# Combine weights of the first expert group: PE transposes instead of a DMA from SBUF, and match_replace instead of a one-hot sum

## The chip, the core and the metric

The kernel runs on one core of a Trainium2 chip. The core has TensorE (PE, matrix products), VectorE (DVE), ScalarE (ACT), GpSimd (POOL) and SyncE (SP, which here only issues DMAs). Each runs its own list of instructions in order and waits for the others by semaphores. The metric is the time of one execution in microseconds (us), lower is better.

## What is computed

Two blocks, each an attention and a feed-forward part added to x by a tanh gate. The part that matters here is the first feed-forward part, a mixture of 32 experts over 1024 tokens. Its router makes one weight per token and expert, `combine`, which scales the hidden activations of the experts:

```python
logits = x @ gate_weight.T
probs = softmax(logits)
top_vals, top_idx = top_k(probs, 8)
renorm = top_vals / clip(sum(top_vals), 1e-12)
cum = cumsum(renorm)
num_keep = minimum(sum(cum < 0.8) + 1, 8)
active = arange(8)[None, :] < num_keep[:, None]
rw = top_vals * active
rw = rw / clip(sum(rw), 1e-12)
combine = sum(one_hot(top_idx, 32) * rw[..., None], axis=1)      # tokens x experts
...
gu = x @ w_gu.T; g, u = split(gu, 2)
out += (silu(g) * u) @ w_d.T * ce[:, None]                        # ce: one expert's column of combine
```

Everything is float32. Most products are made of three products of rounded halves (`three`, lines 278 to 280): high and low parts of both operands, with names that end in hi and lo.

## The kernel before

Tokens lie in 8 tiles of 128. The experts run in 8 groups of 4; a group's 4 x 96 hidden units are cut into 3 parts of 128 rows (4 experts x 32 units), so that the loop has 24 steps. A step makes gate and up products for two halves of 512 tokens (`gate_up`, banks 4 to 7), Silu on ScalarE (`activate`), the product with the combine weights CE and then with up on VectorE (`hidden`), the high half on ScalarE (`hidden_high`), the low half on VectorE (`hidden_low`) and the down products (`down_half`, accumulated in banks 0 to 3). TensorE makes the gate and up products of step it+1 ahead of the down products of step it. The first step's gate and up products and four products with zeros, which open banks 0 to 3, stand ahead of the loop.

CE is a tile of 128 partitions x 8 groups x 1024 tokens: for group m, partition 32 e + j holds the weight of expert 4 m + e, the same for all 32 values of j. VectorE makes `comb` (tokens on partitions) with a one-hot compare against `idxf`, TensorE transposes it (L1294), ScalarE copies it to `combT`, 32 experts on partitions by 1024 tokens (L671). Then SP issues two DMAs: one makes group 0 of CE out of partitions 0 to 3 of combT, each repeated 32 times (L360), and one stores combT to DRAM (L361). The other seven groups are loaded from DRAM, one per group, ahead of that group's expert weights (L366, L351), once the store has landed.

Beside the router run the keys of the later attention: TensorE makes 32 tiles of 128x512 in banks 4 to 7 (`key_tiles`), ScalarE drains them to `kraw` (`keys_out`, semaphore `keys_out_ok`), GpSimd squares them and VectorE sums the squares (`key_sums`). Sixteen of them, chunks 2 and 3, stand between the logits and the transposes of comb. ScalarE then splits the first two expert tiles (L653, `whi`), and GpSimd makes their low parts (L463, `wlo`).

An engine's list is fixed in the code; a semaphore wait stops all that is behind it on that engine. `step` and `settle` make VectorE wait for its own writes.

Of the kernel before, what the change touches and what calls it, by code (L numbers as in the profile page):

```python
# [54 lines left out]
def flamingo(nc, x_d, ctxn_d, ctxT_d, w0_d, cols_d, tailg_d, tailu_d, gates_d, gw_d, moe_d,  # L55
             wq_d, wk_d, wv_d, wo_d, wff_d, w2t_d, out_d, comb_d):
    ctx = ExitStack()
    with ctx:
# [76 lines left out]
        eq = place("eq", [P, TILES, EXPERTS, TOPK], at=phat)  # L135
# [3 lines left out]
        iota32 = place("iota32", [P, EXPERTS], at=o + 2048)  # L139
        iota8 = place("iota8", [P, TOPK], at=o + 2176)  # L140
        keep8 = place("keep8", E8, at=o + 2304)
        top8 = place("top8", E8, at=o + 2560)
        idx8 = place("idx8", E8, U32, at=o + 2816)
        idxf = place("idxf", E8, at=o + 3072)
# [5 lines left out]
        combT = place("combT", [EXPERTS, TOK], at=o + 4608)  # L150
        CE = place("CE", [P, GROUPS, TOK], at=phat)
# [88 lines left out]
        eq_made = sem("eq_made"); eq_weighted = sem("eq_weighted"); comb_ok = sem("comb_ok")  # L240
# [90 lines left out]
        def _(sp):  # L331
# [28 lines left out]
            sp.dma_start(CE[:, 0, :], combT[0:GROUP, :].unsqueeze(1).broadcast_to([GROUP, 32, TOK])).then_inc(ce_ld, 16)  # L360
# [61 lines left out]
        def _(pool):  # L422
# [159 lines left out]
        def _(s):  # L582
# [47 lines left out]
            xt_high(1, (2, 3), 1)  # L630
            s.wait_ge(lg_sub, 1)
# [35 lines left out]
            for t in range(2):  # L667
                split_high(t, t, 0, False)
# [124 lines left out]
        def _(v):  # L793
# [108 lines left out]
            step(V.memset(iota32[:], 1.0))  # L902
            settle()
            step(V.memset(keep8[:, :, 0:1], 0.0))
            step(V.tensor_tensor_scan(iota32[:], iota32[:], iota32[:], -1.0, ALU.mult, ALU.add))
# [11 lines left out]
            for tt in range(TILES):  # L917
                step(V.max_index(idx8[:, tt, :], top8[:, tt, :], lg[:, tt, :]))
# [3 lines left out]
            step(V.tensor_copy(idxf[:], idx8[:]))  # L922
# [9 lines left out]
            step(V.tensor_scalar(cum8[:], cum8[:], THRESHOLD, None, ALU.is_lt))  # L932
            settle()
            step(V.tensor_reduce(s8[:], cum8[:], AX.X, ALU.add))
            settle()
            step(V.tensor_scalar(s8[:], s8[:], 1.0, float(TOPK), ALU.add, ALU.min))
            settle()

            step(V.tensor_tensor(cum8[:], iota32[:, 0:TOPK].unsqueeze(1).broadcast_to(E8), bc(s8[:], E8), ALU.is_lt))
            settle()  # L940
            step(V.tensor_tensor(rw8[:], top8[:], cum8[:], ALU.mult))
            settle()
# [6 lines left out]
            step(V.tensor_tensor(rw8[:], rw8[:], bc(r8[:], E8), ALU.mult))  # L949
            settle()  # L950

            full = [P, TILES, EXPERTS, TOPK]
            V.tensor_tensor(eq[:], idxf[:].unsqueeze(2).broadcast_to(full),
                            iota32[:].unsqueeze(1).unsqueeze(3).broadcast_to(full), ALU.is_equal).then_inc(eq_made, 1)
            v.wait_ge(eq_made, 1)

            def weigh(t0, t1):

# [611 lines left out]
```

## Time and profile before

| what | value |
|---|---|
| median of 3 timed runs | 615.75 us (615.37 to 616.52) |
| span of the profiled execution | 617.4 us |
| time of the profiled execution beside its span | not given |
| busy in the span | PE 567.5, DVE 457.7, POOL 315.0, ACT 314.8 us |
| mean granted TensorE clock | 0.975 of full |

The span goes from the first to the last instruction of one profiled execution. In the views below, times are us from the start of the span, durations us unless marked ns; an entry in brackets is the time in which the engine was idle before the instruction, and what ended it. Matmuls overlap, so their durations don't add up; the distance between starts is what one costs. The granted clock is 1.00 at 2.4 GHz and 0.50 at 1.2 GHz.

### The profile page before, as it was taken

The page shows a single profiled execution, that of the slowest core. Times are in us where ns is not written, and L with a number is a line of the kernel's source. Part 1 is how long each engine was busy: PE and PEld are TensorE (multiplying, and loading weights), DVE is VectorE, ACT ScalarE, POOL GpSimd, SP SyncE. Part 2 cuts the span into 40 slices and gives each one's busy share as a digit, 9 for nine tenths or more (in the row PEclk, how much of TensorE's full clock was granted, in tenths as well). Part 3 has the DMA queues.
Part 4 walks back from the last instruction along what each step waited for, and adds up shares of the span by engine and source line. Part 5 has one row for each costly group of instructions (what it writes and reads, how often), then busy time and mean ns, then how long its engine had stood idle before and what let it go on. Part 6 is the DMA issues. An engine that isn't in the chain of part 4 may idle for free.

```text
span 617.4 us, 10242 instructions
## 1 busy us (share of the span) xinstructions
PE 567.5 (92%) x3105; PEld 477.5 (77%) x3108; DVE 457.7 (74%) x906; ACT 314.8 (51%) x691; POOL 315.0 (51%) x308
## 2 busy tenths in 40 slices
PE   6998719999999999997799999989999999988996
PEld 4697508888888888886688888878888888877875
DVE  2868317887887888767778888898888888974634
ACT  3747203333333333335567777767666666573332
POOL 4443405665665675523566666665577777730000
PEclk9998769999999999999999999999999999999999
DMA  7600125212122121000112222211111111110002
GB/s 239 256 1 1 23 29 151 58 67 84 51 85 75 61 85 51 0 0 10 42 46 77 71 75 76 76 38 53 52 51 51 51 51 51 45 36 18 0 1 68
DMA packets 24985, 36.34 MB, mean 59 GB/s; under 512 B 3104, under 2 KB 20064, under 8 KB 24704
## 3 DMA queue, kind: packets, MB, share of 16 engines
q1 hardware_dynamic: 24960, 36.03, 18.6%
q8 instruction: 13, 0.21, 0.1%
q14 instruction: 12, 0.10, 0.0%
HBM read 25.93 MB, written 1.18 MB: 44 GB/s over the span
## 4 chain that ended last, share of the span: by engine, by line
PE 81%; DVE 7%; DMA 5%; ACT 3%; issue 2%; SPq 1%; POOL 0%; DVEq 0%; ACTq 0%
PE bank L278 23%; PE bank L280 23%; PE bank L279 23%; PE bank L1391 5%; DMA CE<-combT 4%; PE bank L1365 2%; PE bank L1348 2%; DMA x<-in_x 1%; PE bank L1221 1%; PE bank L1327 1%; PE bank L1321 1%; ACT kraw L603 1%; ACT A L611 1%; PE bank L1247 1%; DVE eq L960 1%
## 5 line engine op out<-in xcount | busy, mean ns | idle before, releaser
L711 ACT ACTIVATE Pm<-bank,nbias,qsc 128x256 f32<-128x256 f32 x128 | 72.5, 584 | 59.2 <-DVE nbias L1059 59.2
L647 ACT ACTIVATE hidhi<-hid 128x512 fp32r<-128x512 f32 x48 | 30.4, 633 | 136.3 <-DVE hid L979 129.8
L532 POOL TENSOR_TENSOR Pm<-Pm,prec 128x512 f32<-128x512 f32 x64 | 66.7, 1042 | 52.9 <-DVE prec L1064 52.9
L975 DVE TENSOR_TENSOR act<-act,CE 128x512 f32<-128x512 f32 x48 | 66.0, 1374 | 34.3 <-DMA CE<-combT 21.5
L278 PE MATMUL bank<-XThi,wlo 128*128 128x512 f32 x192 | 76.6, 399 | 14.8 <-DVE hid L979 14.8
L463 POOL TENSOR_TENSOR wlo<-wraw,whi 128x768 fp32r<-128x768 f32 x24 | 44.6, 1860 | 86.7 <-ACT whi L653 86.7
L279 PE MATMUL bank<-XThi,whi 128*128 128x512 f32 x192 | 76.1, 397 | 0.0
L280 PE MATMUL bank<-XTlo,whi 128*128 128x512 f32 x192 | 76.1, 396 | 0.0
L278 PEld LDWEIGHTS bank<-XThi,wlo 128*128 128x128 f32 x192 | 37.0, 193 | 23.1 <-DVE hid L979 15.3
L1055 DVE TENSOR_REDUCE smax<-bank 128x2 f32<-128x512 f32 x64 | 43.7, 683 | 11.1 <-PE bank L280 11.1
L526 POOL TENSOR_TENSOR qsc<-qss,mhalf 128x4 f32<-128x4 f32 x32 | 32.3, 1010 | 37.3 <-DVE qss L1051 37.3
L475 POOL TENSOR_TENSOR ksq<-kraw 128x512 f32 (+1 forms) x32 | 44.2, 1381 | 12.0 <-ACT kraw L603 4.8
L983 DVE TENSOR_TENSOR hidlo<-hid,hidhi 128x512 fp32r<-128x512 f32 x48 | 33.0, 688 | 15.9 <-ACT hidhi L647 15.9
L1391 PEld LDWEIGHTS bank<-ident,Pm 128*128 128x128 f32 x256 | 27.7, 141 | 22.0 <-issue 21.8
L1068 DVE TENSOR_TENSOR PTlo<-bank,PThi 128x512 fp32r<-128x512 f32 x64 | 40.9, 681 | 4.5 <-ACT PThi L716 4.5
L1391 PE MATMUL bank<-ident,Pm 128*128 128x128 f32 x256 | 34.5, 278 | 9.6 <-issue 5.2
L280 PEld LDWEIGHTS bank<-XTlo,whi 128*128 128x128 f32 x192 | 36.9, 192 | 7.9
L279 PEld LDWEIGHTS bank<-XThi,whi 128*128 128x128 f32 x192 | 36.9, 192 | 7.6
L508 POOL TENSOR_TENSOR kn<-kraw,rk 128x512 f32 (+1 forms) x32 | 33.7, 1053 | 14.8 <-PE bank L280 14.8
L278 PE MATMUL bank<-PThi,ctxlo 128*128 128x256 f32 x128 | 38.6, 302 | 1.0 <-DVE PTlo L1068 1.0
L278 PE MATMUL bank<-hidhi,wlo 128*128 128x512 f32 x96 | 37.7, 393 | 0.1
L278 PE MATMUL bank<-khi,qlo 128*128 128x256 f32 x128 | 37.1, 290 | 0.5 <-DVE klo L1040 0.5
(196 smaller groups left out, 1672.1 us busy)
## 6 DMA issues: line engine op xcount, KB each, us to landing
wraw<-in_moe SPq DMA_DIRECT2D x24, 384.0 KB, 3.1
wqraw<-in_wq SPq DMA_DIRECT2D x32, 128.0 KB, 2.2
phhi<-PHhi SPq DMA_DIRECT2D x32, 128.0 KB, 2.0
phlo<-PHlo SPq DMA_DIRECT2D x32, 128.0 KB, 2.1
CE<-combine SPq DMA_DIRECT2D x7, 512.0 KB
wo<-in_wo SPq DMA_DIRECT2D x1, 2048.0 KB, 13.8
wff<-in_wff SPq DMA_DIRECT2D x10, 192.0 KB, 2.6
x<-in_x SPq DMA_DIRECT2D x2, 512.0 KB, 5.8
```

The lines of the kernel that those rows point to most:

```text
L278: mm(out, wl_, mhi, start=start, stop=False, skip_group_check=True)
L279: mm(out, wh_, mhi, start=False, stop=False, skip_group_check=True)
L280: return mm(out, wh_, mlo, start=False, stop=stop, skip_group_check=True)
L463: nc.gpsimd.tensor_tensor(wlo[t][:], wraw[t][:], f32(whi[t][:]), ALU.subtract).then_inc(w_lo, 1)
L475: nc.gpsimd.tensor_tensor(ksq[:], kv, kv, ALU.mult).then_inc(k_squared, 1)
L508: nc.gpsimd.tensor_tensor(kn[:], kraw[:, H * HTILES:(H + 1) * HTILES, bass.ts(n, HD)], rk[:, H * HTILES:(H + 1) * HTILES, bass.ds(n, 1)].b ...
L532: nc.gpsimd.tensor_tensor(pm, pm, prec[par][:, b, :].unsqueeze(2).broadcast_to([P, 2, SEQ]), ALU.mult).then_inc(s_norm, 1)
L711: act_(Pm[par][:, b, i, :], bank[4 + b][:, tile_cols(i, SEQ)], ACT.Exp, bias=nbias[:, b, i:i + 1], scale=qsc[par][:, 2 * b + i:2 * b + i + ...
L975: V.tensor_tensor(act[h][:], act[h][:], CE[:, bass.ds(m, 1), tile_cols(h, HALF)].rearrange("p a b -> p (a b)"), ALU.mult).then_inc(weighte ...
L1055: V.tensor_reduce(smax[:, b, :], bank[4 + b][:].rearrange("p (i m) -> p i m", i=2), AX.X, ALU.max).then_inc(s_max, 1)
L1068: V.tensor_tensor(PTlo[:, b].rearrange("p a b -> p (a b)"), bank[6 + b][:], f32(PThi[:, b].rearrange("p a b -> p (a b)")), ALU.subtract).t ...
L1391: ins = tr(bank[6 + b][:, j * SEQ + i * P:j * SEQ + (i + 1) * P], Pm[par][:, b, i, tile_cols(j)], ident[:])
```

## The change

On VectorE the index search (`max_index`), the one-hot compare and the weighted sum over 32 x 8 go. Now `rw8` holds the kept values (0 for those not kept), `match_replace` writes to `left` a copy of the probabilities in which these values are replaced by 0, and the probabilities minus `left` are the kept ones in their places. They are scaled by the reciprocal of their sum twice: into `combR`, which holds the first four experts only, each repeated 32 times, and into `comb` for all experts. TensorE transposes combR into banks 0 and 3 and ScalarE copies these to group 0 of CE. combT, its store and the loads of groups 1 to 7 stay; the DMA of group 0 goes, and SP now issues group 1 outside the loop.

The first two weight splits move: on ScalarE ahead of the exponential of the router, on GpSimd from after to before the key squares of chunk 2. A one-column Silu stands between chunks 2 and 3 of the key drains, and the loop over these chunks on ScalarE is written out. VectorE's first group is written out ahead of its loop.

```diff
@@ sync
             sp.wait_ge(combT_out, 2)
-            sp.dma_start(CE[:, 0, :], combT[0:GROUP, :].unsqueeze(1).broadcast_to([GROUP, 32, TOK])).then_inc(ce_ld, 16)
             sp.dma_start(comb_d, combT[:]).then_inc(comb_st, 16)
             sp.wait_ge(comb_st, 16)
...
-            with sp.Fori(1, GROUPS) as m:
+            sp.wait_ge(ce0_out, 2)
+            load_combine(1)
+            for t in range(PARTS):
+                load_expert_tile(1, t, False)
+            with sp.Fori(2, GROUPS) as m:
                 apart(sp, ld_x[0], 16)
-                sp.wait_ge(ce_ld, 16 * m)
+                sp.wait_ge(ce_ld, 16 * (m - 1))
                 load_combine(m)
@@ gpsimd
             for c in range(4):
-                if c == 3:
-                    pool.wait_ge(eq_made, 1)
-                    nc.gpsimd.tensor_tensor(eq[:, TILES - 2:], eq[:, TILES - 2:],
-                                            rw8[:, TILES - 2:].unsqueeze(2).broadcast_to([P, 2, EXPERTS, TOPK]),
-                                            ALU.mult).then_inc(eq_weighted, 1)
+                if c == 2:
                     for t in range(2):
                         split_low(t, t)
@@ scalar
+            s.wait_ge(ctx_wk_lo, 5)
+            for t in range(2):
+                split_first(t)
             s.wait_ge(lg_sub, 1)
             act_(lg[:], lg[:], ACT.Exp).then_inc(lg_exp, 1)
-            with s.Fori(2, 4) as ck:
-                keys_out(ck, range(TILES), 4)
-
+            keys_out(2, range(TILES), 4)
+            act_(table_out[:], ones[:], ACT.Silu).then_inc(silu_early, 1)
+            keys_out(3, range(TILES), 4)
+            for h in range(2):
+                s.wait_ge(ce0_tr, h + 1)
+                act_(CE[:, 0, tile_cols(h, HALF)], bank[(0, 3)[h]][:], ACT.Copy).then_inc(ce0_out, 1)
...
-            for t in range(2):
-                split_high(t, t, 0, False)
@@ vector
-            step(V.tensor_scalar(cum8[:], cum8[:], THRESHOLD, None, ALU.is_lt))
...
-            step(V.tensor_tensor(rw8[:], top8[:], cum8[:], ALU.mult))
-            settle()
+            step(V.tensor_copy(rw8[:, :, 0:1], top8[:, :, 0:1]))
+            step(V.scalar_tensor_tensor(out=rw8[:, :, 1:TOPK], in0=cum8[:, :, 0:TOPK - 1], scalar=THRESHOLD,
+                                        in1=top8[:, :, 1:TOPK], op0=ALU.is_lt, op1=ALU.mult))
+            settle()
+            for tt in range(TILES):
+                step(V.match_replace(left[:, tt, :], rw8[:, tt, :], lg[:, tt, :], 0.0))
             step(V.tensor_reduce(s8[:], rw8[:], AX.X, ALU.add))
             settle()
             step(V.tensor_scalar(s8[:], s8[:], 1e-12, None, ALU.max))
+            step(V.tensor_tensor(left[:], lg[:], left[:], ALU.subtract))
             settle()
             step(V.reciprocal(r8[:], s8[:]))
             settle()
...
-            V.tensor_tensor(eq[:], idxf[:].unsqueeze(2).broadcast_to(full),
-                            iota32[:].unsqueeze(1).unsqueeze(3).broadcast_to(full), ALU.is_equal).then_inc(eq_made, 1)
...
+            full = [P, TILES, GROUP, 32]
+            V.tensor_tensor(combR[:], left[:, :, 0:GROUP].unsqueeze(3).broadcast_to(full),
+                            r8[:].unsqueeze(2).unsqueeze(3).broadcast_to(full), ALU.mult).then_inc(combR_ok, 1)
+            V.tensor_tensor(comb[:], left[:], bc(r8[:], [P, TILES, EXPERTS]), ALU.mult).then_inc(comb_ok, 1)
...
             def moe_vec(m, last=False):
-                v.wait_ge(ce_ld, 16 * (m + 1))
+                if isinstance(m, int) and m == 0:
+                    v.wait_ge(ce0_out, 2)
+                else:
+                    v.wait_ge(ce_ld, 16 * m)
@@ tensor
             pe.wait_ge(keys_out_ok, 32)
+            pe.wait_ge(combR_ok, 1)
             for hh in range(2):
-                pe.wait_ge(comb_ok, hh + 1)
+                for i in range(HTILES):
+                    ins = tr(bank[(0, 3)[hh]][:, tile_cols(i)], combR[:, hh * HTILES + i].rearrange("p a b -> p (a b)"), ident[:])
+                ins.then_inc(ce0_tr, 1)
+            pe.wait_ge(comb_ok, 1)
+            for hh in range(2):
                 for i in range(HTILES):
                     ins = tr(bank[1 + hh][0:EXPERTS, tile_cols(i)], comb[:, hh * HTILES + i, :], ident[:])
                 ins.then_inc(comb_tr, 1)
             gate_up(0, 0, 0, True)
             gate_up(0, 0, 1, True)
             pe.wait_ge(combT_out, 2)
+            pe.wait_ge(ce0_out, 2)
```

How the lists of three engines stand now is seen in three places. The line numbers of the changed kernel are some lines off those of before (L278 is L276 there, and so on). VectorE, before, from the eight maxima of the router to the one-hot compare:

```order
L915 MAX top_100<-lg 128x8 x7
L918 MAX_INDEX idx_101<-top_100,lg 128x8 [waits vec_own]
L918 MAX_INDEX idx_101<-top_100,lg 128x8 x7
L919 TENSOR_REDUCE s_106<-top_100 128x8
...
L941 TENSOR_TENSOR rw_105<-top_100,cum_104 128x64 [waits vec_own]
...
L949 TENSOR_TENSOR rw_105<-rw_105,r_107 128x64 [waits vec_own]
L953 TENSOR_TENSOR eq<-idxf,iota_97 128x2048 [waits vec_own]
```

VectorE in the changed kernel, from the scan over the renormalised values (L930) to its first product with CE:

```order
L930 SCALAR_TENSOR_TENSOR cum_99<-keep_96,ren_98 128x64 [waits vec_own]
L933 COPY rw_100<-top_97 128x8 [waits vec_own]
L934 SCALAR_TENSOR_TENSOR rw_100<-cum_99,top_97 128x8x7
L938 MATCH_REPLACE left<-rw_100,lg 128x32 [waits vec_own]
L938 MATCH_REPLACE left<-rw_100,lg 128x32 x7
L939 TENSOR_REDUCE s_101<-rw_100 128x8
L941 TENSOR_SCALAR s_101<-s_101 128x8 [waits vec_own]
L942 TENSOR_TENSOR left<-lg,left 128x256
L944 RECIPROCAL r_102<-s_101 128x8 [waits vec_own]
L947 TENSOR_TENSOR combR<-left,r_102 128x1024 [waits vec_own]
L949 TENSOR_TENSOR comb<-left,r_102 128x256
...
L955 TENSOR_TENSOR act_113<-act_113,CE 128x512 [waits silu,ce0_out]
```

The search and the compare are gone, combR stands ahead of comb, and the first product with CE waits for ScalarE's copies (ce0_out) instead of a DMA. ScalarE in the changed kernel, from the moved splits to the first Silu of the experts:

```order
L631 ACTIVATE whi_107<-wraw_122 128x768 [waits w_ld0,ctx_wk_lo]
L631 ACTIVATE whi_108<-wraw_123 128x768 [waits w_ld1]
L637 ACTIVATE lg<-lg 128x256 [waits lg_sub]
L600 ACTIVATE kraw<-bank 128x512 [waits keys_mm] x8
L639 ACT_TABLE_LOAD
L639 ACTIVATE table_out<-ones 128x1
L600 ACTIVATE kraw<-bank 128x512 [waits keys_mm] x8
L643 ACTIVATE CE<-bank 128x512 [waits ce0_tr] x2
L677 ACTIVATE combT<-bank 32x512 [waits comb_tr] x2
L649 ACTIVATE act_113<-bank 128x512 [waits gate_mm]
```

The two splits and the table load stood between the key drains and the first Silu before; two copies to CE are new. SP in the changed kernel, from the store of combT on:

```order
L358 DMA combine<-combT 32x1024 [waits combT_out]
L363 DMA CE<-combine 128x1x1024 [waits ce0_out,comb_st]
L349 DMA wraw_122<-in_moe 128x768 [waits w_lo,ld_x0]
L349 DMA wraw_123<-in_moe 128x768 [waits w_lo,ld_x0]
L349 DMA wraw_124<-in_moe 128x768 [waits w_lo,ld_x0]
```

The store is now the first of these transfers; before, CE<-combT stood ahead of it.

## Rows read from the trace of the kernel before

**Rows 1.** The page: its head, and the chain's shares by engine.

```profile
span 617.4 us, 10242 instructions
...
PE 81%; DVE 7%; DMA 5%; ACT 3%; issue 2%; SPq 1%; POOL 0%; DVEq 0%; ACTq 0%
```

**Rows 2.** The chain in order of time, 45 to 97 us: start, duration, what.

```profile
66.02 0.60 ACT combT L671
66.63 22.45 DMA CE<-combT
89.34 0.70 DVE act L975
```

**Rows 3.** Timeline of TensorE: start, duration, engine, line, operation, out<-in, tile, count.

```profile
35.56 1.03 PE L1247 MATMUL bank<-ident,xln 128*128 128x128 f32 x8
...
59.35 0.39 PE L280 MATMUL bank<-wklo,ctxThi 128*128 x1
...
65.64 0.78 PE L278 MATMUL bank<-XThi,wlo 128*128 128x512 f32 x1
...
90.88 0.80 PE L278 MATMUL bank<-XThi,wlo 128*128 128x512 f32 x1 [14.83 <-DVE hid L979]
...
95.52 0.39 PE L278 MATMUL bank<-XThi,wlo 128*128 128x512 f32 x1
...
98.25 0.39 PE L278 MATMUL bank<-hidhi,wlo 128*128 128x512 f32 x1
```

**Rows 4.** Timeline of VectorE, router.

```profile
48.14 0.43 DVE L900 TENSOR_TENSOR lg<-lg,s 128x256 f32<-128x256 f32 x1
...
49.81 1.09 DVE L912 TENSOR_TENSOR lg<-lg,r 128x256 f32<-128x256 f32 x1
...
51.89 0.18 DVE L918 FIND_INDEX8 idx<-top,lg 128x8 uint32<-128x32 f32 x1
...
53.02 0.19 DVE L918 FIND_INDEX8 idx<-top,lg 128x8 uint32<-128x32 f32 x1
...
54.16 0.29 DVE L929 TENSOR_TENSOR_SCAN cum<-keep,ren 128x64 f32<-128x64 f32 x1
...
58.97 1.22 DVE L960 TENSOR_TENSOR eq<-eq,rw 128x1024 f32<-128x1024 f32 x1
```

**Rows 5.** Timeline of GpSimd, the first two low parts.

```profile
61.29 4.01 POOL L463 TENSOR_TENSOR wlo<-wraw,whi 128x768 fp32r<-128x768 f32 x2
```

**Rows 6.** Timeline of ScalarE, at five places.

```profile
15.69 1.08 ACT L603 ACTIVATE kraw<-bank 128x512 f32<-128x512 f32 x2
...
51.00 9.46 ACT L603 ACTIVATE kraw<-bank 128x512 f32 x14 [0.35 <-PE bank L280]
...
102.10 0.83 ACT L653 ACTIVATE whi<-wraw 128x768 fp32r<-128x768 f32 x1
...
554.96 1.28 ACT L751 ACT_TABLE_LOAD   x1
556.25 0.20 ACT L751 ACTIVATE table_out<-ones 128x1 f32<-128x1 f32 x1
```

**Rows 7.** DMA issues, us to landing last; then the weight loads issued 89 to 93.

```profile
result<-x SPq DMA_DIRECT2D x4, 256.0 KB, 2.3
...
combine<-combT SPq DMA_DIRECT2D x1, 128.0 KB, 22.1
...
DMA to landing us min/median/max: 10.4/10.5/10.7
```

**Rows 8.** Stretches: window, length, busy of PE, PEld, DVE, ACT, POOL, clock, DMA.

```profile
61.60:65.00 3.40, 0.65 (x5) 0.34 (x6) 3.37 (x3) 0.92 (x2) 3.40 (x2) 0.86 0.02 5
65.00:70.50 5.50, 5.50 (x16) 4.25 (x17) 1.51 (x4) 2.47 (x3) 4.33 (x5) 0.50 0.20 31
...
306.00:310.00 4.00, 4.00 (x18) 3.31 (x17) 2.45 (x6) 1.26 (x5) 2.02 (x2) 0.57 0.30 98
```

More of the change, by code:

```diff
@@ L150, in flamingo @@
         combT = place("combT", [EXPERTS, TOK], at=o + 4608)
+        left = place("left", [P, TILES, EXPERTS], at=o + 8704)
+        combR = place("combR", [P, TILES, GROUP, 32], at=o + 9728)
         CE = place("CE", [P, GROUPS, TOK], at=phat)
@@ L239, in flamingo @@
         gate_split = sem("gate_split"); logits = sem("logits"); lg_sub = sem("lg_sub"); lg_exp = sem("lg_exp")
-        eq_made = sem("eq_made"); eq_weighted = sem("eq_weighted"); comb_ok = sem("comb_ok")
+        combR_ok = sem("combR_ok"); comb_ok = sem("comb_ok"); ce0_tr = sem("ce0_tr"); ce0_out = sem("ce0_out")
+        silu_early = sem("silu_early")
         comb_tr = sem("comb_tr"); combT_out = sem("combT_out"); comb_st = sem("comb_st"); ce_ld = sem("ce_ld")
@@ L630, in _, with split_first @@
             xt_high(1, (2, 3), 1)
+            def split_first(t):
+                s.wait_ge(w_ld[t], 16)
+                act_(whi[t][:], wraw[t][:], ACT.Copy).then_inc(w_hi, 1)
+            s.wait_ge(ctx_wk_lo, 5)
+            for t in range(2):
+                split_first(t)
             s.wait_ge(lg_sub, 1)
             act_(lg[:], lg[:], ACT.Exp).then_inc(lg_exp, 1)
-            with s.Fori(2, 4) as ck:
-                keys_out(ck, range(TILES), 4)
+            keys_out(2, range(TILES), 4)
[4 more added lines that the diff above has]
+                act_(CE[:, 0, tile_cols(h, HALF)], bank[(0, 3)[h]][:], ACT.Copy).then_inc(ce0_out, 1)
             def activate(n2, h, free):
@@ L916, in _ @@
             settle()
-            for tt in range(TILES):
-                step(V.max_index(idx8[:, tt, :], top8[:, tt, :], lg[:, tt, :]))
             step(V.tensor_reduce(s8[:], top8[:], AX.X, ALU.add))
@@ L921, in _ @@
             step(V.tensor_scalar(s8[:], s8[:], 1e-12, None, ALU.max))
-            step(V.tensor_copy(idxf[:], idx8[:]))
             settle()
@@ L948, in _ @@
             settle()
-            step(V.tensor_tensor(rw8[:], rw8[:], bc(r8[:], E8), ALU.mult))
-            settle()
-            full = [P, TILES, EXPERTS, TOPK]
-            V.tensor_tensor(eq[:], idxf[:].unsqueeze(2).broadcast_to(full),
-                            iota32[:].unsqueeze(1).unsqueeze(3).broadcast_to(full), ALU.is_equal).then_inc(eq_made, 1)
-            v.wait_ge(eq_made, 1)
-            def weigh(t0, t1):
-                t = slice(t0, t1)
-                return V.tensor_tensor(eq[:, t], eq[:, t],
-                                            rw8[:, t].unsqueeze(2).broadcast_to([P, t1 - t0, EXPERTS, TOPK]), ALU.mult)
-            step(weigh(0, HTILES))
-            settle()
-            V.tensor_reduce(comb[:, 0:HTILES], eq[:, 0:HTILES], AX.X, ALU.add).then_inc(comb_ok, 1)
-            step(weigh(HTILES, TILES - 2))
-            settle()
-            v.wait_ge(eq_weighted, 1)
-            V.tensor_reduce(comb[:, HTILES:TILES], eq[:, HTILES:TILES], AX.X, ALU.add).then_inc(comb_ok, 1)
+            full = [P, TILES, GROUP, 32]
+            V.tensor_tensor(combR[:], left[:, :, 0:GROUP].unsqueeze(3).broadcast_to(full),
+                            r8[:].unsqueeze(2).unsqueeze(3).broadcast_to(full), ALU.mult).then_inc(combR_ok, 1)
+            V.tensor_tensor(comb[:], left[:], bc(r8[:], [P, TILES, EXPERTS]), ALU.mult).then_inc(comb_ok, 1)
             def hidden(m, n2, h):
@@ L996, in _ @@
                 key_sums(0, c)
-            with v.Fori(0, GROUPS - 1) as m:
+            moe_vec(0)
+            with v.Fori(1, GROUPS - 1) as m:
                 moe_vec(m)
```

13 lines of the change are left out of this document (removed).

## The prediction

> **What bounds the kernel now.** I read the page first: the span is 617.4 us and the chain that ended last is TensorE for 81% of it, with DMA as the third engine at 5% [rows 1]. TensorE busy for most of a span is an average; what a change in one stage is worth shows where TensorE waits. So next the chain in order of time between 45 and 97 us, which is the passage from the router to the expert loop: VectorE makes the combine weights, ScalarE copies the transposed combT (ends 66.6), and then one transfer, CE<-combT, holds the chain for 22.45 us until VectorE's first act*CE at 89.34 [rows 2]. Then the timeline of TensorE. The last key product starts at 59.35, the first gate/up product at 65.64, and the products stop inside the third gate/up half until 90.88, with 14.83 us of idle put down to VectorE's hid, which itself had waited for CE [rows 3]. From 95.52 on products follow each other: twelve from 95.52 to 98.25, 0.2275 us each [rows 3]. So this passage holds two losses of TensorE: about 5.9 us between the key products and the first gate/up product, and the CE wait with the slow products around it.
>
> **What the change removes.** The transfer CE<-combT leaves the path. CE's group 0 is now made by VectorE (combR, each weight repeated 32 times), eight transposes of 128x128 on TensorE and two copies on ScalarE. Also gone: eight index searches, the compare over 128x2048, two products and two reductions on VectorE, and a product on GpSimd.
>
> **VectorE's new chain.** Up to the eight maxima it is as before; the index searches start at 51.89 and the last at 53.02, so seven pairs take 1.13 us, 0.161 a pair [rows 4]. The replaced steps begin where those began, about 51.8. From the last search to the end of the scan (54.16 + 0.29 = 54.45) it is 1.4 us, and these steps stay, less one cast [rows 4]. Then a copy and a masked product, 0.35 together (two of the steps of some 0.25 that make up that 1.4, overlapping). Eight match_replace follow. No row shows one; the nearest is the pair for an index search over the same 32 elements, 0.161, and the far one a 128x256 product at 0.43 [rows 4]; 1.3 us or at most 3.4. I take 1.3, as it is the same walk over the same tile with eight values. Then a reduction and a scalar step 0.45, a subtraction over 128x256 0.43, a reciprocal 0.25, and combR over 128x1024, for which the row of the eq product of the same size has 1.22 [rows 4]. Sum 1.4 + 0.35 + 1.3 + 0.45 + 0.43 + 0.25 + 1.22 = 5.4, so combR stands at 57.2. The moved GpSimd pair (wlo, 4.01 us for two [rows 5]) now runs beside the router's first steps. What that can cost is in [rows 4]: a 128x256 product of two SBUF operands takes 0.43 and another of the same form, which runs beside GpSimd, 1.09. One such instruction more is 0.7 us: combR at 57.9, comb 0.4 later.
>
> **ScalarE's new chain, which now decides.** TensorE's first transpose waits for keys_out_ok 32 as well as for combR. Before, fourteen drains of the keys take 9.46 us from 51.00 and end at 60.46 [rows 6], 0.68 each, TensorE's pace. The two whi splits that followed now stand ahead of the exponential, in a stretch where ScalarE was idle. Into the drains, after the 24th, goes a table load and a one-column Silu: 1.28 and 0.20 [rows 6]. The 24th ends at 60.46 - 8 x 0.68 = 55.0; the next drain begins at 56.5. Two drains in a row take 1.08, so one more costs 0.49 [rows 6]. Four banks are there, so TensorE's 29th tile, due at 56.9, waits for the 25th drain until 57.1; its last product ends some 0.2 later than 59.74, and ScalarE has caught up by the last drain: 60.75 instead of 60.46. Cover of 2.8 us over combR, so VectorE's chain is hidden; if match_replace took its upper price, it would still just be (60.0).
>
> The row shows the Silu beginning 0.01 us after the table load's end [rows 6]. The Trainium skill ("ScalarE: Activation LUTs", What ACT_TABLE_LOAD costs) states 1.283 us for the load, as the trace has it, and a drain of about 1.38 us besides, 2.66 for each switch. By that, as an estimate, TensorE would stand still for some 1.6 us and the sum would be 1.3 us worse. This row shows no such drain behind the load; with one row to look at I keep a longer switch as a rival.
>
> **From the drains to the loop.** Eight 128x128 transposes take 1.03 us [rows 3]; the eight for comb are narrower, but I give them the same. The first gate/up product begins at 60.8 + 2.0 = 62.8, against 65.64: **2.8 us** gained. The CE copies end about 62.5, while the Silu of the first half can't start before six products, 64.2. From there hid is ready at 66.4 and hidlo near 68, and TensorE asks for hidlo only after 36 products, at 71.8: no wait for VectorE is left.
> Before, 65.64 to 95.52 is 29.88 us [rows 3] and holds 42 products (24 gate/up, 6 and 6 of the third half, 6 of the first down) and four products with zeros. At the 0.2275 us of the rows behind 95.52 and 0.2 each for the four, which have 512 columns as well, that is 9.55 + 0.8 = 10.4. Gained: **19.5 us**. This contains the 14.83 us idle and the products at half clock on both sides of it.
>
> **Behind it.** The loop is bound by TensorE before and after, so what was gained stays if loads are in time. SP now stores comb, waits for its landing, then loads CE 1 and the weights of the next group. Before, the store is listed with 22.1 us, but it was issued right behind CE<-combT and landed with it; the nearest store, result<-x of twice the size, lands in 2.3 [rows 7]. At the rate of the removed transfer (512 KB in 22.4) it would be 5.6. I take 2.3: it reads 32 partitions, not 4. combT is done at about 63.9, so CE 1 is issued at 66.3, the weights at 67.2; two such loads landed 10.4 to 10.7 after issue [rows 7], now 77.9. ScalarE split them at 102.10 without a wait [rows 6]; on the new time scale that is 102.10 - 22.3 = 79.8. Cover 1.9 us.
> Past the loop nothing is touched.
>
> **Sum.** 617.4 - 2.8 - 19.5 = 595.1 for the profiled span. No time of that execution is given beside its span; the three timed runs have a median of 615.75, 1.65 below it. The gain is a stretch of idle time, so I move it over whole: 615.75 - 22.3 = 593.45.
>
> **Rivals.**
> 1. The clock stays low into the loop. The granted clock was 0.86 in 61.60 to 65.00, after the key products had ended and four small transposes had run, and then 0.50 in 65.00 to 70.50 [rows 8]: the lower of the two levels, 1.2 GHz, under dense products. If the pause of 1 us and the 2 us of transposes bring it down now as well, some 5 us of products run at half speed: +2.4, 595.9. For it: the old drop. Against: the pause there was 5.9 us long and mostly idle, the new one is half as long and mostly at work.
> 2. ScalarE's drains end later: if the switch costs the time of the load's row twice, the 25th drain begins at 57.8, the 29th tile at 58.4 instead of 56.9, and the last drain ends near 61.95, 1.2 later: 594.65. The skill's page named above has a switch of that kind. Against: in the one row the Silu follows at once.
> 3. The reload is late. At 5.6 us for the store the weights land at 81.2, +1.4: 594.9. If the listed 22.1 were the store's own, they land at 97.7, 18 us late, and the products restart at the low clock, +1.9: 613.3. Against: it shared its queue.
> 4. Slower than before: match_replace. It stands on VectorE ahead of combR, eight times, with 2.8 us of cover. Each 0.1 us over 0.161 costs 0.8; it shows from 0.51 us each, and the kernel is slower by more than 0.2% from 0.161 + (2.8 + 22.3 + 1.2) / 8 = 3.45 us each. At 4 us: 593.45 + 8 x 3.84 - 2.8 = 621.4. The rows of its kind, 0.16, speak against it.
> 5. The clock past the loop. In 306 to 310 it was 0.57 [rows 8], so 3.4 us at the lower level, 1.7 us of work. That stage pauses often; shifted by 22 us, the drop can fall away or another come: 591.75 or 595.15.
>
> **How the numbers follow.** Chances: forecast 0.60, rival 1 0.17, rival 2 0.06, rival 3 0.05 (0.01 of it the long form), rival 4 0.02, rival 5 0.10. The time is the forecast's, 593.4. Low end: rival 5's 591.75 and the transposes of comb at half of the price, 0.5, with the rest of rounding: 591.0. High end: rival 1 with rival 2, 597.1. 0.2% (1.2 us) is about what a measurement of this kernel can tell from no change. All cases but rival 4 end over 1.2 us faster: faster 0.97, same 0.01, slower 0.02.
>
> **What would show it.** No wait of VectorE for a DMA ahead of the first act*CE; the first transpose of combR released by ScalarE's last drain near 60.8, not by VectorE; combR's product done near 58; the first gate/up product near 62.8 and products without a gap up to the loop; granted clock 1.00 from 60 on; the store landing in 2 to 4 us; no wait of ScalarE for weights near 79.8. The prediction is wrong if TensorE pauses anywhere between 63 and 82, or if match_replace takes over 0.5 us.

## The result, and the profile after

The changed kernel takes 595.93 us (median of 4 runs, 595.16 to 597.01) against 616.13 us for the kernel before (4 runs beside it, 615.37 to 618.12). The ratio is 0.9661, 95% interval 0.9641 to 0.968: about 20.9 us or 3.4% faster. Its profiled execution took 596.7 us with a span of 594.9, so its time is 1.8 us longer than its span; it is 1.8 or 1.9 in every run of this study but e4's, where it is 2.1 or 2.2.

The head of the page of the changed kernel, and the chain's shares by engine, for [rows 1]:

```profile
span 594.9 us, 10188 instructions
...
PE 90%; DVE 3%; ACT 3%; issue 2%; DMA 1%; POOL 1%; SPq 0%; DVEq 0%; ACTq 0%
```

The span fell by 22.5 us, TensorE went from 81% to 90% of the chain and DMA from 5% to 1%. The chain in order of time around the passage, for [rows 2] (start, duration, what):

```profile
59.99 0.61 ACT kraw L600
...
60.64 1.09 PE bank L1278 x8
61.73 0.87 PE bank L1283 x8
62.60 0.24 PE bank L276
```

ScalarE's last key drain hands over to the transposes, and these to the products; no transfer stands there any more. TensorE's timeline, for [rows 3]; the last row answers to 95.52 there:

```profile
59.56 0.39 PE L278 MATMUL bank<-wklo,ctxThi 128*128 x1
60.64 1.09 PE L1278 MATMUL bank<-ident,combR 128*128 128x128 f32 x8 [0.69 <-ACT kraw L600]
61.57 1.04 PE L1283 MATMUL bank<-ident,comb 128*32 128x128 f32 x8
62.36 0.48 PE L276 MATMUL bank<-XThi,wlo 128*128 128x512 f32 x1
...
72.92 0.39 PE L276 MATMUL bank<-XThi,wlo 128*128 128x512 f32 x1
```

VectorE in the router, for [rows 4], with the first and last match_replace, combR and the first product with CE, which now waits for ScalarE's act and no DMA:

```profile
47.28 1.23 DVE L906 TENSOR_TENSOR lg<-lg,s 128x256 f32<-128x256 f32 x1
...
53.44 0.17 DVE L938 MATCH_REPLACE8 left<-rw,lg 128x32 f32<-128x32 f32 x1
...
54.57 0.17 DVE L938 MATCH_REPLACE8 left<-rw,lg 128x32 f32<-128x32 f32 x1
...
55.67 1.22 DVE L947 TENSOR_TENSOR combR<-left,r 128x1024 f32<-128x1024 f32 x1
...
64.74 0.69 DVE L955 TENSOR_TENSOR act<-act,CE 128x512 f32<-128x512 f32 x1 [4.59 <-ACT act L649]
```

ScalarE, for [rows 6]: the table load between the drains, the drains behind it, the copies to CE and the split of the first weight tile of the next group.

```profile
54.88 1.28 ACT L639 ACT_TABLE_LOAD   x1
56.17 0.20 ACT L639 ACTIVATE table_out<-ones 128x1 f32<-128x1 f32 x1
56.28 4.30 ACT L600 ACTIVATE kraw<-bank 128x512 f32<-128x512 f32 x8
61.33 1.08 ACT L643 ACTIVATE CE<-bank 128x512 f32<-128x512 f32 x2 [0.75 <-PE bank L1278]
...
78.26 0.83 ACT L661 ACTIVATE whi<-wraw 128x768 fp32r<-128x768 f32 x1
```

The store, for [rows 7] (last column: us to landing), and the stretches from the drains into the loop, for [rows 8] (last but two: the granted clock):

```profile
combine<-combT SPq DMA_DIRECT2D x1, 128.0 KB, 2.0
```

```profile
61.60:65.00 3.40, 3.40 (x22) 2.85 (x20) 0.26 (x1) 2.36 (x5) 0.75 (x1) 1.00 0.17 39
65.00:70.00 5.00, 5.00 (x24) 3.71 (x23) 3.87 (x7) 1.12 (x2) 0.00 (x0) 1.00 0.56 131
```

**A table for all that follows.** Three starts on TensorE cut a span into four pieces: K, the last key product; G, the first gate/up product; E, the first product of the second step (95.52 before, 72.92 after). Between G and E lie the same 42 products and 4 with zeros in every kernel. Each row is one profiled execution.

| kernel | K | G - K | E - G | E - K | span - E | time, median |
|---|---|---|---|---|---|---|
| before (profile ahead of the prediction) | 59.35 | 6.29 | 29.88 | 36.17 | 521.9 | 616.13 |
| e1 before again | 57.29 | 4.34 | 29.35 | 33.69 | 521.7 | 616.12 |
| e12 before, VectorE first | 60.76 | 5.10 | 28.39 | 33.49 | 521.1 | 616.21 |
| e3 new router, old DMA | 59.29 | 1.88 | 30.25 | 32.13 | 521.2 | 614.84 |
| e2 old router, group 0 loaded | 57.31 | 6.28 | 16.73 | 23.01 | 521.9 | 603.81 |
| e11 new router, group 0 loaded | 59.41 | 1.88 | 16.89 | 18.77 | 521.3 | 601.06 |
| e4 old router, transposes | 59.12 | 7.44 | 11.06 | 18.50 | 521.1 | 600.39 |
| changed | 59.56 | 2.80 | 10.56 | 13.36 | 522.0 | 595.93 |
| e5 changed again | 59.34 | 2.80 | 10.56 | 13.36 | 521.8 | 596.40 |
| e6 late splits | 59.63 | 3.70 | 10.62 | 14.32 | 521.8 | 597.56 |
| e7 no early Silu | 58.97 | 2.80 | 10.56 | 13.36 | 521.9 | 596.35 |
| e8 no drain wait | 59.26 | 1.90 | 10.54 | 12.44 | 521.8 | 595.31 |
| e9 sixteen more | 61.07 | 2.80 | 10.56 | 13.36 | 522.0 | 596.03 |
| e10 forty-eight more | 59.20 | 9.46 | 11.23 | 20.69 | 522.3 | 602.78 |

The last piece is the same within 1.2 us in all fourteen, so nothing was given back past the passage. The whole effect is in E - K: 36.17 to 13.36, that is 22.81, if the first profile of before is the measure, and 20.33 if e1's is. The timed difference of the medians, 20.2, speaks for the second, if K is alike on average in both kernels.

### The profile page after: what moved, and what is told of

Same layout as the page of the kernel before. It is cut to its first block, busy times and chain, and to the rows that moved or that the text cites. A ratio compares the mean times of both kernels' runs of the same rounds, so it can differ in the third digit from the quotient of the medians.

```text
span 594.9 us, 10188 instructions
## 1 busy us (share of the span) xinstructions
PE 564.7 (95%) x3116; PEld 475.5 (80%) x3116; DVE 452.1 (76%) x897; ACT 316.9 (53%) x694; POOL 312.1 (52%) x307
## 4 chain that ended last, share of the span: by engine, by line
PE 90%; DVE 3%; ACT 3%; issue 2%; DMA 1%; POOL 1%; SPq 0%; DVEq 0%; ACTq 0%
PE bank L276 25%; PE bank L277 25%; PE bank L278 24%; PE bank L1381 5%; PE bank L1355 2%; PE bank L1338 2%; PE bank L1177 1%; PE bank L1311 1%; PE bank L1205 1%; PE bank L1317 1%; ACT kraw L600 1%; PE bank L1183 1%; DMA ctxT<-in_ctxT 1%; PE bank L1231 1%; ACT A L608 0%
## 5 line engine op out<-in xcount | busy, mean ns | idle before, releaser
L955 DVE TENSOR_TENSOR act<-act,CE 128x512 f32<-128x512 f32 x48 | 65.2, 1358 | 18.1 <-ACT act L649 18.1
L276 PE MATMUL bank<-XThi,wlo 128*128 128x512 f32 x192 | 75.0, 390 | 0.0
L278 PE MATMUL bank<-XTlo,whi 128*128 128x512 f32 x192 | 74.7, 389 | 0.0
L277 PE MATMUL bank<-XThi,whi 128*128 128x512 f32 x192 | 74.7, 389 | 0.0
L1381 PEld LDWEIGHTS bank<-ident,Pm 128*128 128x128 f32 x256 | 27.6, 141 | 21.8 <-issue 21.6
L276 PEld LDWEIGHTS bank<-XThi,wlo 128*128 128x128 f32 x192 | 36.0, 188 | 7.6
L278 PEld LDWEIGHTS bank<-XTlo,whi 128*128 128x128 f32 x192 | 36.0, 188 | 7.6
L505 POOL TENSOR_TENSOR kn<-kraw,rk 128x512 f32 (+1 forms) x32 | 33.7, 1053 | 14.8 <-PE bank L278 14.8
L276 PE MATMUL bank<-PThi,ctxlo 128*128 128x256 f32 x128 | 38.6, 302 | 1.0 <-DVE PTlo L1052 1.0
L276 PE MATMUL bank<-khi,qlo 128*128 128x256 f32 x128 | 37.2, 291 | 0.5 <-DVE klo L1024 0.5
L276 PE MATMUL bank<-hidhi,wlo 128*128 128x512 f32 x96 | 37.5, 390 | 0.1
```

The source lines that it names most:

```text
L276: mm(out, wl_, mhi, start=start, stop=False, skip_group_check=True)
L277: mm(out, wh_, mhi, start=False, stop=False, skip_group_check=True)
L278: return mm(out, wh_, mlo, start=False, stop=stop, skip_group_check=True)
L505: nc.gpsimd.tensor_tensor(kn[:], kraw[:, H * HTILES:(H + 1) * HTILES, bass.ts(n, HD)], rk[:, H * HTILES:(H + 1) * HTILES, bass.ds(n, 1)].b ...
L955: V.tensor_tensor(act[h][:], act[h][:], CE[:, bass.ds(m, 1), tile_cols(h, HALF)].rearrange("p a b -> p (a b)"), ALU.mult).then_inc(weighte ...
L1381: ins = tr(bank[6 + b][:, j * SEQ + i * P:j * SEQ + (i + 1) * P], Pm[par][:, b, i, tile_cols(j)], ident[:])
```

## The experiments

**e1: the kernel before, unchanged.**

> The kernel before once more, unchanged, for a second profile and the spans of its timed runs. The span fell by 22.5 us (617.4 to 594.9), but the timed median by 20.2. Theory: the passage from the first gate/up product to the even products (29.9 us) is the same in every run, and the profiled run of before lost some 2 us more than its timed runs in short falls of the clock elsewhere; so the second profile shows 29.9 +- 0.3 in this passage, and spans spread by 1.5 to 3.5 us, in steps, with the granted clock going along. Rival: the CE transfer itself varies, and takes 20 us or less in the faster runs.

Measured: 616.12 us (10 runs, 614.47 to 619.04), ratio 0.9993 (0.9974 to 1.0013) to the 19 other runs of before. The transfer is the same to the hundredth, but it starts 4.15 us earlier than in [rows 2]. Chain of e1:

```profile
59.25 0.68 DVE eq L960
...
59.95 1.23 DVE comb L969
...
61.87 0.60 ACT combT L671
...
62.48 22.45 DMA CE<-combT
...
85.19 0.70 DVE act L975
```

So the rival (the transfer's length varies) falls, and the theory is half wrong too: the passage is not the same in each run. About 2.1 us of the 4.15 lie ahead of K (57.29 instead of 59.35), and 2.1 between K and the transfer. Most of the second part (1.59) shows in one instruction, the second product with the one-hot. Both engines' rows in e1, then VectorE's in the profile ahead of the prediction, where GpSimd's row is that of [rows 5], 61.29, and then both in e2, a kernel below with the same router:

```profile
59.22 4.16 POOL L463 TENSOR_TENSOR wlo<-wraw,whi 128x768 fp32r<-128x768 f32 x2
59.23 0.68 DVE L960 TENSOR_TENSOR eq<-eq,rw 128x512 f32<-128x512 f32 x1
```

```profile
61.37 2.27 DVE L960 TENSOR_TENSOR eq<-eq,rw 128x512 f32<-128x512 f32 x1
```

```profile
59.23 4.02 POOL L463 TENSOR_TENSOR wlo<-wraw,whi 128x768 fp32r<-128x768 f32 x2
59.29 2.29 DVE L960 TENSOR_TENSOR eq<-eq,rw 128x512 f32<-128x512 f32 x1
```

In e1 the two start 0.01 us apart (GpSimd's row is the earlier one, where the expectation of e12 below has VectorE's) and VectorE's product takes 0.68; where GpSimd had started 0.08 or 0.06 us ahead it took 2.27 or 2.29. Of the remaining 0.5 us 0.4 are the transposes of comb behind it, which ran at the lower clock in the first profile (1.07 from their start to combT's, 0.65 in e1). The Trainium skill ("SBUF — State Buffer", Who interferes with whom) states that a VectorE instruction with two SBUF inputs and a GpSimd instruction that reads SBUF exclude each other, and that the order of issue decides which of them is blocked; the rows agree in that one of the two is slowed each time, 0.68 or 2.27 on one side and 4.16 instead of 4.01 on the other; which was issued first in e1, starts 0.01 us apart do not show.

**e12: only that tie taken away.**

```diff
                                             ALU.mult).then_inc(eq_weighted, 1)
+                    pool.wait_ge(comb_ok, 2)
                     for t in range(2):
                         split_low(t, t)
```

> The kernel before with one wait more: GpSimd starts the first weight splits (wlo) only when VectorE has finished comb. In the profiles of before, VectorE's second product with the one-hot (128x512) took 2.27 where GpSimd's wlo had started 0.08 us ahead of it and 0.68 where it started 0.01 us ahead of GpSimd. Theory: this tie is what moves the passage of the kernel before by 2 us from run to run; here VectorE is always first, so the product takes 0.68, the copies of combT end 5.2 us behind the start of the last key product (7.3 in the profile of rows 2), and from that key product to the first product of the second step it is 33.7 us instead of 36.2; the first gate/up product comes later (wlo is ready 2 us behind comb) and this is hidden by the 22.45 us transfer. Time: that of the quicker runs of before, about 1 us under its median, 615. Rival: the scatter comes from the transfer or from elsewhere; then the distance of 7.3 or 36.2 returns, or the later wlo pushes the end out, 616 to 618.

Measured: 616.21 us (12 runs, 615.26 to 617.36) against 616.68 (17 runs, 614.71 to 619.11), ratio 0.999 (0.9975 to 1.0004). The chain of e12:

```profile
62.00 0.68 DVE eq L961
...
64.63 0.60 ACT combT L672
...
65.24 22.45 DMA CE<-combT
```

The product takes 0.68, combT ends 4.5 us behind K (5.2 expected, 7.3 in [rows 2]), and E - K is 33.49 (33.7 expected): the mechanism is shown in the trace. In the time it isn't: the interval holds 1. That none of 12 runs is over 617.4, and 3 of 17 of before are over 618.6 (10 of all 66 are over 618), fits the theory, but could be chance.

**The rest of the scatter, K.** The logits products (48, of 32 columns each) start 0.11 us apart at the granted clock 1.00 and 0.21 apart at 0.50, the key products behind them 0.23 and 0.43 apart. Each of the fourteen profiles has one stretch at the lower level here. It lasts from about 45.4 to 48.8 us in e1, 43.5 to 50.4 in the first profile of before and 42.7 to 53.0 in e9, and K comes at 57.29, 59.35 and 61.07. In e1 and e2 the clock falls within the first key products, in the other twelve within the logits products. It is the same work in the old and the new kernel, and both scatter by it. What decides where the clock falls was not tried.

**e3 and e4: one half of the change each.** e3 keeps the new router and puts the DMA back; e4 keeps the transposes and the copies to CE and puts the one-hot back.

```diff
@@ e3, against the changed kernel
+            sp.dma_start(CE[:, 0, :], combT[0:GROUP, :].unsqueeze(1).broadcast_to([GROUP, 32, TOK])).then_inc(ce_ld, 16)
             sp.dma_start(comb_d, combT[:]).then_inc(comb_st, 16)
...
-            V.tensor_tensor(combR[:], left[:, :, 0:GROUP].unsqueeze(3).broadcast_to(full),
...
-            pe.wait_ge(combR_ok, 1)
@@ e4, against the changed kernel
-                step(V.match_replace(left[:, tt, :], rw8[:, tt, :], lg[:, tt, :], 0.0))
...
+            V.tensor_tensor(eq[:], idxf[:].unsqueeze(2).broadcast_to(full),
+                            iota32[:].unsqueeze(1).unsqueeze(3).broadcast_to(full), ALU.is_equal).then_inc(eq_made, 1)
...
+            V.tensor_copy(combR[:], comb[:, :, 0:GROUP].unsqueeze(3).broadcast_to([P, TILES, GROUP, 32])).then_inc(combR_ok, 1)
```

> The changed kernel with the old transfer CE<-combT put back: new router, early splits and early Silu stay, combR, its transposes and the copies to CE go. Theory: the router's gain only starts the transfer earlier, combT done at 62.3 instead of 66.6, CE at 84.8 instead of 89.1: 4.5 us faster than before, 611.5 us. Rival: the router's steps were the larger half of the gain: 10 us or more, 606 or less.

> The changed kernel with the old one-hot router put back (index search, compare, weighted sums, with GpSimd's part), and combR as a repeated copy of comb; the transposes to CE stay. Theory: VectorE's chain loses its cover, combR stands near 65.1 instead of 56.9, 4.5 us after ScalarE's last drain, and the clock falls in the pause, 2.4 more: 6 to 7 us slower than the changed kernel, 602 us. Rival: the router was hidden by the key products anyway: within 1 us of the changed kernel, 596.5.

e3 measured 614.84 us (10 runs), ratio 0.9974 (0.9956 to 0.9992); e4 600.39 us (4 runs; 602 expected), ratio 0.9731 (0.9704 to 0.9758). Chain of e3, then TensorE in e4:

```profile
59.72 0.61 ACT kraw L597
...
61.02 1.08 ACT combT L671 x2
...
62.11 22.46 DMA CE<-combT
...
84.59 0.70 DVE act L946
```

```profile
63.71 1.49 PE L1316 MATMUL bank<-ident,combR 128*128 128x128 f32 x8 [4.20 <-DVE combR L987]
64.99 1.92 PE L1321 MATMUL bank<-ident,comb 128*32 128x128 f32 x8
```

In e3 CE lands at 84.6, where it was expected (84.8), but the gain is 1.6 us and not 4.5: the start of the transfer in the usual run of before is nearer to e1's 62.5 than to the 66.6 on which the expectation was built. E - K says the same: 33.69 to 32.13, 1.56 us. In e4 the one-hot's combR is uncovered: TensorE waits 4.20 for it instead of 0.69 (0.69 of it is the copy that makes combR from comb), and the 16 transposes and the products behind them run partly at the lower clock (granted 0.61 in 63.7 to 66 us and 0.73 in 66 to 69; G comes 2.85 us behind the first transpose, not 1.72, and E - G is 0.50 longer). 3.51 + 1.13 + 0.50 = 5.14 is the difference of E - K to the changed kernel. So the new router with the moved splits is worth 1.6 us beside the old DMA (4.0, if the first profile of before is the measure), and the router alone some 5 beside the transposes; the path of group 0 alone brings most of the gain.

**e2 and e11: group 0 from DRAM,** as groups 1 to 7 are, behind the store of combT; e2 with the old router, e11 with the new one.

```diff
@@ e2, against the kernel before (e11 has the same two lines in the changed kernel, without combR)
-            sp.dma_start(CE[:, 0, :], combT[0:GROUP, :].unsqueeze(1).broadcast_to([GROUP, 32, TOK])).then_inc(ce_ld, 16)
             sp.dma_start(comb_d, combT[:]).then_inc(comb_st, 16)
             sp.wait_ge(comb_st, 16)
...
+            load_combine(0)
             with sp.Fori(1, GROUPS) as m:
```

> The kernel before, but group 0 of CE is loaded from DRAM like the other seven, after combT has been stored; no transposes, router untouched. Theory: the transfer was slow because it read all from four partitions. Then combT is done at 66.6, the store lands in 2.0, the load of 512 KB takes 5 to 7 us as for the other groups, CE stands at 75 to 76, TensorE pauses 1 us instead of 15, and with the half-clock products gone too 15 us are saved: 601 us. Rival: writing 512 KB of repeated rows is what takes 22 us, wherever it comes from: CE stands near 91, 618 us.

> The changed router, but group 0 of CE is loaded from DRAM behind the store of combT, as groups 1 to 7 are; combR, its transposes and the copies to CE are left out. Theory, from the run that did this with the old router (store 1.96, load 7.6 us): combT done near 62, store 64.2, CE near 72 and hid near 73.5, while TensorE asks for it near 70: it stands still for some 3 us, +2 to +4 against the changed kernel, 598 to 600. Rival 1: the transposes and copies cost about as much as the load (0 to +1), and what the change needed was only the shorter router and the DRAM source. Rival 2: the pause brings the clock down as before and it costs 5 or more.

e2 measured 603.81 us (4 runs; 601 expected), ratio 0.979 (0.9764 to 0.9815); e11 601.06 us (4 runs), ratio 0.9744 (0.9716 to 0.9772). Chain of e2, then of e11:

```profile
63.97 0.60 ACT combT L671
...
64.58 1.96 DMA combine<-combT
...
66.56 7.60 DMA CE<-combine
...
74.41 0.70 DVE act L975
```

```profile
62.23 2.00 DMA combine<-combT
...
64.24 7.93 DMA CE<-combine
...
72.19 0.70 DVE act L946
```

The same 512 KB, each weight repeated 32 times, reach the same place in 7.6 to 7.9 us from DRAM and in 22.45 from four partitions of SBUF: the source was slow and not the repeated write. That it is the four partitions, and not any source in SBUF, no run here separates. 512 KB in 22.45 us is 23.4 GB/s. The Trainium skill ("SBUF — State Buffer", Door 1: The DMA port swizzle) puts partitions 0 to 3 behind one port, with 27.6 GB/s measured at 1 MiB; by that the transfer would take 19.0 us, as an estimate, and the trace lies 18% above it. In e2 TensorE stood still for 3.42 us and not 1, its products came back at the lower clock (0.50 in 75.9 to 79 us), and VectorE had lost the tie with GpSimd, as the rows under e1 show. In e11 CE comes at 72.2, as expected, but the loss is 5 us and not 2 to 4, as its second rival had it: TensorE stands still for 4.44 us, then, from the fourth on, its products start 0.43 apart (granted clock 0.62 in 73.5 to 78 us), which costs about 1.9 more (seven of them 0.43 instead of 0.23 apart, 0.5 in the rest), and the eight transposes saved give back 0.92; 4.44 + 1.9 - 0.92 = 5.4, and E - K differs by 5.41. So the transposes are needed beside the short router.

**e5 to e8: the yardstick, and what stands around the transposes.**

```diff
@@ e6, late_splits: on ScalarE (GpSimd's two wlo move behind its chunk 2 in the same way)
-            for t in range(2):
-                split_first(t)
...
             keys_out(3, range(TILES), 4)
+            for t in range(2):
+                split_first(t)
@@ e7, no_early_silu
-            act_(table_out[:], ones[:], ACT.Silu).then_inc(silu_early, 1)
@@ e8, no_drain_wait: on TensorE
-            pe.wait_ge(keys_out_ok, 32)
             pe.wait_ge(combR_ok, 1)
...
+            pe.wait_ge(keys_out_ok, 32)
             gate_up(0, 0, 0, True)
```

> The changed kernel as it is, once more, as the yardstick for the three kernels run beside it. Theory: the passage into the expert loop is set by ScalarE's last key drain, which follows TensorE's own pace, and not by the router chain on VectorE (3.7 us of cover: combR ready 56.9, last drain ends 60.6); so, unlike the kernel before, whose router chain ended up to 4 us apart from run to run, this one should lie within 1.5 us of 595.9, and its first gate/up product within 0.3 us of the same distance behind the last key product (2.8). Rival: the router's scatter goes on here too, and single runs lie 3 us or more apart.

> The first two weight splits (whi on ScalarE, then wlo on GpSimd) stand again behind the key drains, as in the kernel before; everything else is the changed kernel. Theory: the two whi splits (1.6 us for both) delay the copies to CE and combT behind them, and wlo (first of two near 2 us each) is there only near 63.5, while the first gate/up product starts at 62.4 without them: TensorE starts 1.0 to 1.5 us later, 597.0 to 597.5. Rival 1: it is hidden, 595.9, because gate/up's first products need only whi and the low part comes third. Rival 2: GpSimd, which then runs wlo beside VectorE's first products with CE, costs more, +3 us or above. Also looked at: VectorE's product that took 1.23 beside GpSimd should be back at 0.43, which is covered and brings nothing.

> The one-column Silu between the key drains is left out, so that the table load falls to the first Silu of the experts. Theory: the load of 1.28 us then stands behind the copies of combT (end 63.4) and the first Silu starts near 64.7 instead of 64.0; TensorE asks for the first hidden tile some 3.6 us after it is ready, so nothing is lost; the key drains lose a stop that cost 0.2 us: -0.2 to 0 against the changed kernel, 595.8. Rival: the load is on the path of the first half, act and then hid come 1.3 us late and TensorE stands still: +0.6 to +1.3, 597.

> TensorE does not wait for the last key drain ahead of the transposes of combR and comb (they write banks 0 to 3, the keys banks 4 to 7); it waits for it ahead of the first gate/up product instead. Theory: the 0.69 us of idle time ahead of the transposes is filled, the first transpose starts near 59.8 instead of 60.64, and the first gate/up product near 61.5 instead of 62.4; the loop is bound by TensorE, so this goes through: -0.8 us, 595.1. Rival: the weight splits or ScalarE's copies, or a wait in the loop, take its place: 0, 595.9.

| run | median of 5 | from, to | ratio to before | 95% |
|---|---|---|---|---|
| e5 | 596.40 | 594.90, 597.77 | 0.9675 | 0.965, 0.97 |
| e6 | 597.56 | 594.72, 597.60 | 0.968 | 0.9653, 0.9706 |
| e7 | 596.35 | 595.88, 597.58 | 0.9679 | 0.9657, 0.9702 |
| e8 | 595.31 | 594.00, 596.28 | 0.9651 | 0.9628, 0.9675 |

The intervals overlap, so times alone don't separate these four; the passages do, since E - K repeats to the hundredth where K does not. e5: G - K is 2.80 again, but the runs lie 2.9 us apart, not within 1.5 us of 595.9: the scatter ahead of K goes on, nearly as wide as the rival's 3 us. TensorE in e6, then in e8:

```profile
63.33 0.50 PE L276 MATMUL bank<-XThi,wlo 128*128 128x512 f32 x1 [0.66 <-POOL wlo L464]
```

```profile
59.49 1.03 PE L1277 MATMUL bank<-ident,combR 128*128 128x128 f32 x8
60.37 1.04 PE L1282 MATMUL bank<-ident,comb 128*32 128x128 f32 x8
61.16 0.48 PE L276 MATMUL bank<-XThi,wlo 128*128 128x512 f32 x1
```

e6: the first gate/up product waits for GpSimd, and E - K grows by 0.96 (1.0 to 1.5 expected). VectorE's product that took 1.23 beside GpSimd is back at 0.42, and that brings nothing, since it was covered. So the splits have to be moved, and the move is worth 1 us. e8: the wait of 0.69 is gone and E - K falls by 0.92 (0.8 expected); this is the shortest passage of the study. ScalarE in e7:

```profile
62.78 1.28 ACT L648 ACT_TABLE_LOAD   x1
64.08 0.60 ACT L648 ACTIVATE act<-bank 128x512 f32<-128x512 f32 x1
```

The first act starts at 64.08, the load right ahead of it; E - K stays 13.36. The early Silu does nothing for the time, either way.

**e9 and e10: how much cover match_replace has.** Both repeat it on the same tiles and write to a spare tile, so only time is added.

```diff
@@ e9 (e10 with range(6))
+            for more in range(2):
+                settle()
+                for tt in range(TILES):
+                    step(V.match_replace(spare[:, tt, :], rw8[:, tt, :], lg[:, tt, :], 0.0))
```

> Sixteen more match_replace on VectorE ahead of combR, on the same tiles, written to a spare tile that nothing reads: two more rounds of the eight, 16 x 0.161 = 2.6 us. Theory: combR is ready at 59.5 instead of 56.9, still ahead of the last key drain (60.6), so the time does not change: 595.9, and the first transpose stays released by ScalarE. Rival: VectorE's chain is on the path, by the key squares or comb behind it: +2.6, 598.5.

> Forty-eight more match_replace ahead of combR, 7.7 us. Theory: the 3.7 us of cover are used up; combR is ready near 64.6, the first transpose is released by VectorE, and the first gate/up product starts 4.0 us later, 599.9; the products that follow may run at the lower clock after a pause of 5 us, as in the kernel before (0.50 in 65.0 to 70.5), which costs up to 2.4 more: 602.3 at most. Rival: all 7.7 us come through: 603.6. A slope of 1 behind the cover of 3.7 is what the prediction's fourth rival rests on.

e9 measured 596.03 us (4 runs), ratio 0.9656 (0.9624 to 0.9688); e10 602.78 us (4 runs), ratio 0.9768 (0.9738 to 0.9797). The first transposes in e9, then in e10, and e10's clock:

```profile
62.15 1.09 PE L1283 MATMUL bank<-ident,combR 128*128 128x128 f32 x8 [0.69 <-ACT kraw L601]
```

```profile
65.36 1.94 PE L1283 MATMUL bank<-ident,combR 128*128 128x128 f32 x8 [5.77 <-DVE combR L952]
```

```profile
65.30:70.00 4.70, 4.64 (x19) 3.96 (x20) 1.88 (x5) 2.37 (x4) 3.35 (x4) 0.50 0.00 0
```

Sixteen more change nothing: ScalarE still releases the transposes. Forty-eight more take 8.5 us, 1.41 for each round of eight with its settle, so that combR came at 65.2 and not at 64.6. Behind the cover TensorE waits 5.77 instead of 0.69, 5.08 more, and pays again with the clock: transposes and first products at 0.50, 1.58 up to G and 0.67 behind it. 5.08 + 1.58 + 0.67 = 7.33 is the whole difference of E - K; the 602.3 at most of the expectation was 0.5 short. On this path 5.08 us of wait beyond the cover cost 7.33.

## Why the prediction was right, and where it was not

- **The bound and what is removed:** right. VectorE waits for no DMA ahead of the first act*CE, and e2, e3 and e4 show that the transfer out of four partitions was the passage's main cost.
- **VectorE's chain:** combR was to stand at 57.9 and does at 56.9. The logits ended 0.85 us earlier in this profile than in that of before (first key product of chunk 2 at 46.17, not 47.02); counted from there it is 10.7 against 10.9. A match_replace pair takes 0.161, as its neighbour in [rows 4] did (rival 4 falls), and the moved wlo costs one product 0.8 (1.23 instead of 0.43; 0.7 predicted).
- **ScalarE decides:** right. Its last drain ends at 60.58 (60.75 predicted) and releases the first transpose at 60.64. The cover is 3.7 us, not 2.8, and e9 and e10 lie on the two sides of it.
- **The table load:** 1.28 us, the Silu 0.01 behind it and the next drain 0.11 behind the Silu's start. The Trainium skill ("ScalarE: Activation LUTs", What ACT_TABLE_LOAD costs) has a drain of about 1.38 us besides; the trace here disagrees, at this place as at the end of the kernel before, and the measurement decides. Rival 2 falls.
- **From the drains to the loop:** G at 62.36 (62.8 predicted), because the 16 transposes take 1.72 us and not 2.0; then 10.56 us to E (10.4 predicted). The granted clock is 1.00 throughout: rival 1 falls for this kernel, while e4, e10 and e11, whose pauses are 4.2 to 5.8 us long, show it.
- **Behind it:** the store lands in 2.0 us (2.3 predicted), the weights were issued at 66.2, and ScalarE splits them at 78.26 without a wait. Rival 3 falls. Past E nothing changed (521.9 and 522.0), so rival 5 did not come, though the clock dips there as before (0.78 in 284 to 290 us; 0.57 in 306 to 310 before [rows 8]).
- **Where it was wrong:** the sum on the span was 595.1 and the span is 594.9, but the time was to be 593.4 and is 595.93, the gain 20.2 to 20.9 us instead of 22.3. That 595.93 is also the time of rival 1 is a coincidence, as its clock did not fall. The step that failed is "the gain is a stretch of idle time, so I move it over whole". The profiled execution was not a typical one: with the 1.8 us that lie around the other spans it took 619.2 us, an estimate, more than any of the 66 timed runs of before (614.47 to 619.11). The sign of it was in the prediction's own sum: the timed median lay 1.65 under this span, where a time is 1.8 over its span. In it VectorE had lost the tie with GpSimd, and that was counted as a cost that the change removes in every run. The terms built on it are the 2.8 of the start and part of the 19.5: together 22.3 predicted, 22.81 by that profile, 20.33 by e1's. With e1's 33.69 in place of 36.17 the first profile adds up to 59.35 + 33.69 + 521.9 + 1.8 = 616.7, and the median of the 66 runs is 616.6. That the tie costs 2 us is shown by the traces of e1 and e12; how often it is lost is not settled, since e2's profile lost it too.

## What to carry to other kernels

A profile of one execution has its own luck: put its time beside the timed runs first, and where it lies outside them, look for what it lost that the others did not, before its idle time is counted as gain. To give a few rows to all partitions, transposes of an operand that repeats them (1.1 us of TensorE, and 1.2 us of VectorE and 1.1 us of copies beside other work) beat the way through DRAM here (some 10 us), and this beats a DMA out of four partitions (22.45 us). What a shorter chain is worth depends on who waits behind it: the same router was worth 1.6 us ahead of the transfer and 5 ahead of the transposes, where 2.8 us more on VectorE (e9) cost nothing.

## What the runs showed of the hardware that was not expected

- A difference of 0.05 to 0.07 us in the start of two instructions went with 1.6 us: 0.68, or 2.27 and 2.29, for the same VectorE product beside GpSimd, while GpSimd took 4.16 for its two splits beside the short product, 4.01 and 4.02 beside the long one, and 3.59 in the changed kernel.
- The clock falls within the logits products or the first key products, which follow each other without a pause, at another moment in each execution; between the profiles all that follows moves by up to 3.8 us (K from 57.29 to 61.07), most of it by this.
- After the pauses of 4.2 to 5.8 us in e4, e10 and e11 TensorE ran at the lower clock (0.50 in 65.3 to 70 us of e10; in e11 from the fourth product on), after that of 0.69 us in the changed kernel it did not. The length of one pause alone does not tell which it will be: after pauses of 1.07, 1.17 and 1.27 us in e12 the clock was 0.58 in 66 to 68 us, after 1.78 and 1.17 us in e1 it was 1.00 in 62 to 65.
